# Attention and ternary MLP block on 8 cores: fp16 high parts of the probabilities from a second exponential, and a new order of the work on every engine

## The diff under test

`probs_high` no longer casts `probs`: it applies the exponential to the score bank a second time and writes the fp16 result. So it waits for the scores, not for the first exponential. The remainder then needs both results, and whoever overwrites a score bank now waits for both readers. Besides this, the order lists of TensorE, ScalarE, VectorE and GpSimd are rewritten from end to end; no product, size or transfer is added or removed. The last third of the lists (the MLP) is left out below; there the same calls are interleaved in another order.

```diff
@@ -298,6 +298,7 @@
                 nc.gpsimd.tensor_tensor(V_lo[:, :, :], V_pair[:, :, :], V_hi[:, :, :], ALU.subtract).then_inc(v_lo_set, 1)
 
             def probs_low(c, g):
+                pool.wait_ge(*exp_ready(c, g))
                 pool.wait_ge(*high_ready(c, g))
                 nc.gpsimd.tensor_tensor(p_lo[c][:, g, :], probs[c][:, g, :], p_hi[c][:, g, :], ALU.subtract
                                         ).then_inc(p_pool_lo_set[c], 1)
@@ -320,20 +321,19 @@
             chain(nc.gpsimd.tensor_tensor(mask4[:, :], kmask[:, 0:4], kmask[:, 4:8], ALU.add))
             selectors()
             inverse_deviation(0, 0, 0)
-            inverse_deviation(0, 0, 1)
             chain(nc.gpsimd.memset(ctx_left[:, :, :, LH:], 0.0))
             chain(nc.gpsimd.memset(KL_hi[:, :, LH:], 0.0))
             chain(nc.gpsimd.memset(KL_lo[:, :, LH:], 0.0))
+            inverse_deviation(0, 0, 1)
             chain(nc.gpsimd.memset(zeros[:, :], 0.0))
             assert done[0] == N_CONST["sel"], done
-            left_keys(KL_hi, kT_hi, kT_hi_set, kl_hi_set)
+            band(lmask[:, :].rearrange("p (s a) -> p s a", s=2), [[-P // 2, 2], [-NL, HQ]], [[P // 2, 2], [NL, HQ]], NL)
             inverse_deviation(0, 1, 0)
-            left_keys_for_maxima()
             inverse_deviation(0, 1, 1)
-            band(lmask[:, :].rearrange("p (s a) -> p s a", s=2), [[-P // 2, 2], [-NL, HQ]], [[P // 2, 2], [NL, HQ]], NL)
-            left_keys(KL_lo, kT_lo, kT_lo_set, kl_lo_set)
             band(pmask[:, :], [[-KP, 2]], [[KP, 2]], KP)
             assert done[0] == N_CONST["masks"], done
+            left_keys_for_maxima()
+            left_keys(KL_hi, kT_hi, kT_hi_set, kl_hi_set)
             pair_keys_low()
             values(0)
             pool.wait_ge(pool_chain, done[0])
@@ -341,8 +341,9 @@
                 chain(nc.gpsimd.tensor_copy(V[:, :, DH].rearrange("p (a b) -> p a b", b=b),
                                             mask[:, :].unsqueeze(1).broadcast_to([r, HEADS // b, b])))
             assert done[0] == N_CONST["V"], done
+            values_high_low()
+            left_keys(KL_lo, kT_lo, kT_lo_set, kl_lo_set)
             values(1)
-            values_high_low()
             probs_low(0, 0)
             probs_low(1, 0)
             inverse_deviation(1, 0, 0)
@@ -420,8 +421,8 @@
                 nc.scalar.activation(probs[c][:, g, :], s_bank[c][g], ACT.Exp).then_inc(exp_done[c], 1)
 
             def probs_high(c, g):
-                act.wait_ge(*exp_ready(c, g))
-                copy(p_hi[c][:, g, :], probs[c][:, g, :], p_act_hi_set[c])
+                act.wait_ge(sp_done[c], (KT - 1) * QUADS + g + 1)
+                nc.scalar.activation(p_hi[c][:, g, :], s_bank[c][g], ACT.Exp).then_inc(p_act_hi_set[c], 1)
 
             def output_T(c, j):
                 act.wait_ge(oT_done[c], j + 1)
@@ -457,11 +458,11 @@
 
             act.dma_start(ctx_s[:, :, :], ctx).then_inc(in_ctx, 16)
             context_rows()
+            first_tokens_T(0)
+            selectors_copy()
+            first_tokens_T(1)
+            first_queries_high(0)
             keys_T()
-            first_tokens_T(0)
-            first_tokens_T(1)
-            selectors_copy()
-            first_queries_high(0)
             first_queries_high(1)
             values_copy(0)
             second_tokens_T()
@@ -471,58 +472,58 @@
             maxima_T(0)
             weight_size(0, W1_s, in_w1, 1)
             exponentials(0, 0)
+            probs_high(0, 0)
             exponentials(0, 1)
-            probs_high(0, 0)
             probs_high(0, 1)
             exponentials(0, 2)
+            probs_high(0, 2)
             exponentials(0, 3)
+            probs_high(0, 3)
             exponentials(0, LEFT)
             maxima_T(1)
-            probs_high(0, 2)
-            probs_high(0, 3)
             exponentials(1, 0)
+            probs_high(1, 0)
             exponentials(1, 1)
             exponentials(1, 2)
-            probs_high(1, 0)
             exponentials(1, 3)
             probs_high(1, 1)
+            output_T(0, 0)
             probs_high(1, 2)
-            output_T(0, 0)
-            probs_high(1, 3)
             output_T(0, 1)
             gate_tanh()
+            probs_high(1, 3)
+            exponentials(1, LEFT)
             weight_size(1, W2_s, in_w2, 0)
-            exponentials(1, LEFT)
             weight_size(1, W2_s, in_w2, 1)
+            output_T(1, 0)
             gelu_table()
-            output_T(1, 0)
+            output_T(1, 1)
             x2_T(0)
-            output_T(1, 1)
             gelu(0, 0)
             gelu(0, 1)
+            gelu(0, 2)
             hidden_high(0, 0)
...
@@ -589,6 +590,7 @@
                 nc.vector.tensor_copy(p_hi[c][:, g, :], probs[c][:, g, :]).then_inc(p_dve_hi_set[c], 1)
 
             def probs_low(c, g):
+                dve.wait_ge(*exp_ready(c, g))
                 dve.wait_ge(*high_ready(c, g))
                 nc.vector.tensor_tensor(p_lo[c][:, g, :], probs[c][:, g, :], p_hi[c][:, g, :], ALU.subtract
                                         ).then_inc(p_dve_lo_set[c], 1)
@@ -653,31 +655,31 @@
 
             nc.vector.memset(warm[:, :], 0.0).then_inc(warm_set, 1)
             nc.vector.memset(ones[:, :], 1.0).then_inc(ones_set, 1)
-            nc.vector.memset(ones_h[:, :], 1.0).then_inc(ones_set, 1)
             statistics(0, 0, 0, x_s[0], in_x[0], 16)
             variance(0, 0, 0)
             statistics(0, 0, 1, x_s[0], in_x[0], 16)
+            nc.vector.memset(ones_h[:, :], 1.0).then_inc(ones_set, 1)
             variance(0, 0, 1)
             normalize(0, 0, 0, x_s[0], xn[0])
             normalize(0, 0, 1, x_s[0], xn[0])
-            keys_low()
-            pair_keys_high(0)
-            statistics(0, 1, 0, x_s[1], in_x[1], 16)
-            pair_keys_high(1)
-            variance(0, 1, 0)
-            pair_keys_high(2)
-            statistics(0, 1, 1, x_s[1], in_x[1], 16)
-            variance(0, 1, 1)
-            pair_keys_high(3)
-            first_queries_low(0)
             for c in range(HALVES):
                 nc.vector.memset(nm[c][:, :, :, :], 0.0).then_inc(nm_zero, 1)
+            statistics(0, 1, 0, x_s[1], in_x[1], 16)
+            statistics(0, 1, 1, x_s[1], in_x[1], 16)
+            variance(0, 1, 0)
+            first_queries_low(0)
+            pair_keys_high(0)
+            pair_keys_high(1)
+            pair_keys_high(2)
+            variance(0, 1, 1)
+            keys_low()
+            normalize(0, 1, 0, x_s[1], xn[1])
+            pair_keys_high(3)
             first_queries_low(1)
-            normalize(0, 1, 0, x_s[1], xn[1])
             normalize(0, 1, 1, x_s[1], xn[1])
             maxima(0, 0)
+            maxima(0, 1)
             leftover_maxima(0)
-            maxima(0, 1)
             all_maxima(0, 0)
             all_maxima(0, 1)
             second_queries_low()
@@ -685,51 +687,51 @@
             leftover_maxima(1)
             all_maxima(1, 0)
             maxima(1, 1)
+            probs_low(0, 1)
             all_maxima(1, 1)
-            probs_low(0, 1)
             probs_low(0, 2)
             probs_low(0, 3)
             weight_scale(0)
             nearest(0, W1_s, 0)
             head_outputs(0, 0)
             head_outputs(0, 1)
+            nearest(0, W1_s, 1)
             probs_low(1, 1)
             probs_low(1, 2)
             probs_low(1, 3)
             residual(0, 0)
+            residual(0, 1)
+            statistics(1, 0, 0, x2[0], x2_set[0], 1)
+            statistics(1, 0, 1, x2[0], x2_set[0], 2)
+            variance(1, 0, 0)
+            variance(1, 0, 1)
+            head_outputs(1, 0)
+            head_outputs(1, 1)
             ternary(0, W1_t, 0)
-            statistics(1, 0, 0, x2[0], x2_set[0], 1)
-            residual(0, 1)
-            variance(1, 0, 0)
-            statistics(1, 0, 1, x2[0], x2_set[0], 2)
-            nearest(0, W1_s, 1)
-            variance(1, 0, 1)
+            ternary(0, W1_t, 1)
             normalize(1, 0, 0, x2[0], x2n[0])
-            head_outputs(1, 0)
             normalize(1, 0, 1, x2[0], x2n[0])
-            ternary(0, W1_t, 1)
-            head_outputs(1, 1)
             weight_scale(1)
+            residual(1, 0)
+            statistics(1, 1, 0, x2[1], x2_set[1], 1)
             x2_low(0)
-            residual(1, 0)
-            nearest(1, W2_s, 0)
-            statistics(1, 1, 0, x2[1], x2_set[1], 1)
-            ternary(1, W2_t, 0)
             variance(1, 1, 0)
             residual(1, 1)
...
@@ -858,6 +860,7 @@
                 pe.wait_ge(mx_red[c], SUB)
                 if c:
                     pe.wait_ge(*exp_ready(0, 3))
+                    pe.wait_ge(*high_ready(0, 3))
                 for K, q in ((K_hi, q_hi), (K_lo, q_hi), (K_hi, q_lo)):
                     if q is q_lo:
                         pe.wait_ge(q_lo_set[c], (SUB, 1)[c])
@@ -925,9 +928,11 @@
 
                     if c == 0:
                         pe.wait_ge(*exp_ready(0, 1))
```

(131 more changed lines are left out.)

## The computation

```python
x = x + tanh(g_xattn) * attention(layernorm(x), ctx, ctx, Wq, Wk, Wv, Wo)   # 16 heads of 16, 77 keys, softmax
x = x + tanh(g_ffn) * mlp(layernorm(x), W1, b1, W2, b2)                     # 256 -> 1024 -> 256, exact gelu
# mlp: weights are ternary: clip(round(w / mean(|w|)), -1, 1)
# x (4, 1024, 256), ctx (4, 77, 256), all float32; queries: x, keys and values: ctx
```

## Where the time went without the edit

| | before |
|---|---|
| time, median of 2 runs | 54.26 us (54.05 to 54.46) |
| profiled execution | 53.89 us, span 52.2 us |
| spans of the cores | 51.7 to 52.2 us |
| granted TensorE clock | 0.985 to 1.000 of full |
| busy share TensorE / VectorE / ScalarE / GpSimd | 86% / 73% / 68% / 39% |
| chain that ended last: TensorE / VectorE / DMA | 49% / 23% / 12% of the span |

### Its profile

The page is one execution under the profiler, slowest core; times in us unless marked ns, Lnnn a source line. Parts: engine busy times, 40 slices in busy tenths (PEclk is TensorE's granted clock), DMA queues, the critical chain, the costliest instruction groups (busy, mean ns, idle before and its releaser), DMA issues.

```text
span 52.2 us, 1342 instructions; the slowest of 8 cores (51.7 to 52.2 us)
## 1 busy us (share of the span) xinstructions
PE 45.1 (86%) x466; PEld 37.5 (72%) x466; DVE 37.9 (73%) x93; ACT 35.6 (68%) x79; POOL 20.6 (39%) x59
## 2 busy tenths in 40 slices
PE   1999969599999983999999948999999999999700
PEld 1999859368876542888588946788878888888500
DVE  3008365999937999499999979999879609886610
ACT  0905169205679999999996995398989999950000
POOL 3754940888996053003400780005610694000000
PEclk9999999999999888999999999999999999999999
DMA  0596999989981000000000000000000000000442
GB/s 0 62 372 93 242 339 303 308 263 333 338 276 69 0 0 6 0 0 13 0 0 6 0 0 0 0 13 0 0 0 0 0 0 0 0 13 0 155 171 76
DMA packets 2023, 4.50 MB, mean 86 GB/s; under 512 B 224, under 2 KB 992, under 8 KB 1760
## 3 DMA queue, kind: packets, MB, share of 16 engines
q1 hardware_dynamic: 1872, 4.33, 27.7%
q10 hardware_dynamic: 144, 0.08, 0.9%
HBM read 3.89 MB, written 0.52 MB: 84 GB/s over the span
## 4 chain that ended last, share of the span: by engine, by line
PE 49%; DVE 23%; DMA 12%; issue 3%; POOL 2%; SPq 2%; ACT 2%; DVEq 1%
PE psum L983 13%; PE psum L1002 13%; DMA x_s<-x 12%; DVE p_lo L593 6%; PE psum L959 4%; PE psum L807 4%; PE psum L793 3%; DVE o_s L602 2%; DVE nm_pair L569 2%; POOL rstd L260 2%; PE psum L757 2%; PE psum L823 2%; DVE x L609 2%; PE psum L866 1%; DVE w_int L634 1%
## 5 line engine op out<-in xcount | busy, mean ns | idle before, releaser
L1002 PE MATMUL psum<-W_t,h_lo 128*128 128x256 f16 x32 | 7.3, 273 | 0.0
L1002 PE MATMUL psum<-W_t,h_hi 128*128 128x256 f16 x32 | 7.3, 272 | 0.0
L644 DVE TENSOR_TENSOR h_lo<-h_f,h_hi 128x512 f16<-128x512 f32 x8 | 5.9, 759 | 1.9 <-ACT h_hi L358 1.9
L451 ACT ACTIVATE h_f<-psum,small_s 128x256 f32<-128x256 f32 x16 | 6.8, 477 | 0.2 <-PE psum L983 0.2
L257 POOL TENSOR_TENSOR var_eps<-mean_var,eps 128x1 f32<-128x1 f32 x8 | 1.9, 233 | 11.0 <-DVE mean_var L536 11.0
L983 PE MATMUL psum<-x2T_lo,W_t 128*128 128x256 f16 x32 | 6.1, 273 | 0.0
L983 PE MATMUL psum<-x2T_hi,W_t 128*128 128x256 f16 x32 | 6.1, 273 | 0.0
L420 ACT ACTIVATE probs<-psum 128x512 f32<-128x512 f32 x10 | 5.4, 608 | 0.4 <-PE psum L902 0.4
L260 POOL TENSOR_TENSOR rstd<-var_eps,neg_half 128x1 f32<-128x1 f32 x8 | 5.1, 642 | 0.6
L744 PE MATMUL psum<-ones 128*128 128x128 f32 x20 | 4.3, 404 | 1.2 <-DVE ones L655 1.2
L744 PEld LDWEIGHTS psum<-ones 128*128 128x128 f32 x20 | 4.1, 314 | 1.2 <-DVE ones L655 1.2
(11 more groups left out here) (131 smaller groups left out, 118.4 us busy)
## 6 DMA issues: line engine op xcount, KB each, us to landing
W_s<-W SPq DMA_DIRECT2D x2, 1024.0 KB, 10.9
x_s<-x SPq DMA_DIRECT2D x2, 256.0 KB, 4.7
out<-y SPq DMA_DIRECT2D x4, 128.0 KB, 1.8
Wk_s<-Wk SPq DMA_DIRECT2D x1, 256.0 KB, 3.5
Wq_s<-Wq SPq DMA_DIRECT2D x1, 256.0 KB, 5.0
Wv_s<-Wv SPq DMA_DIRECT2D x1, 256.0 KB, 6.3
Wo_s<-Wo SPq DMA_DIRECT2D x1, 256.0 KB, 9.8
small_s<-small SPq DMA_DIRECT2D x1, 133.0 KB, 9.8
```

The lines of the kernel that those rows point to most:

```text
L451: nc.scalar.activation(h_f[c][:, f, :], f_bank[n % 3][:, 0:TOK], ACT.Gelu, bias=b1[:, f:f + 1]).then_inc(gelu_done, 1)
L644: nc.vector.tensor_tensor(h_lo[c][:, 2 * i:2 * i + 2, :], h_f[c][:, 2 * i:2 * i + 2, :], h_hi[c][:, 2 * i:2 * i + 2, :], ALU.subtract).the ...
L1002: ins = nc.tensor.matmul(y_bank[c][j][:, 0:D], part[c][:, f, cols], W2_t[:, f, :], start=(f == 0 and part is h_hi), stop=(f == FT - 1 and ...
```

## On the chip

Slower: a run takes 4.7% more time than it did.

| | before | after |
|---|---|---|
| time, median of all runs (lowest to highest) | 54.37 us (54.03 to 55.39, 10 runs) | 58.36 us (56.40 to 68.00, 11 runs) |
| ratio, with its 95% interval | | 1.047 (1.037 to 1.058) |
| profiled execution | 53.89 us, span 52.2 us | 58.16 us, span 56.4 us |
| spans of the cores | 51.7 to 52.2 us | 53.2 to 56.4 us |
| granted TensorE clock of the cores | 0.985 to 1.000 | 0.969 to 1.000 |

The change makes the kernel slower. The ratio compares only the fast executions of both kernels, of which the changed one had two in twelve (56.40 and 57.20 us; the profiled one is not among them), so it is smaller than the ratio of the two medians. In the one run of 68.00 us two cores had a mean granted clock of 0.68 and 0.67; no trace of it exists, and its cause is open.

What follows compares the result with a forecast made beforehand. Bound in turns by a chain of small steps, ScalarE and VectorE, then from the MLP nearly TensorE alone. Terms 0.9 + 1.1 - 0.7 - 0.9 + 0.2 gave about 0.6 us later: 54.8 us, between 53.3 and 56.1.

Steps and rivals of the forecast that it cites:

- the early output projection: Before the MLP: the whole output projection is done by then, taking about 0.9 us out of the stretch behind it.
- The second exponential itself costs nothing.: ScalarE's high parts: 608 against 645 ns for the cast, so eight save about 0.3 us of ScalarE.
- The key product moved into the chain delays the first exponential by 0.9 us, to 18.1 us.: At the start: keys behind the first query product, K_hi ready near 11.6 us, first exponential 0.9 us later.
- Alternating exponentials delays the second half, 1.1 us net.: In the middle: score banks need both readers, second half's remainders come about 2 us later; 1.1 us in the sum.
- The grouped residuals give back 0.7 us.: Ahead of the ternary weights: both residuals and statistics run earlier, giving back some 0.7 us.

## Looking back

### Why the prediction was wrong

The forecast was 54.8 us, slower by 0.6 us, with 56.1 us as its upper end and a chance of 0.28 for slower by over 2%. The direction was right, the size was not: the ratio is 1.047 (1.037 to 1.058), some 2.5 us. **Two losses add up. Every core is slower even at full clock, 53.4 us against 52.0 us in the median, above all because the second half's scores and exponentials come later (1.2 us more from the first exponential to the last high part). And TensorE runs part of the time at 1.2 GHz instead of 2.4 GHz on some cores, and the slowest of eight cores sets the time.** In each of the twelve executions the slowest core had a mean granted clock below 0.98. The places are the gap between the warm-up products and the first transposes, where the key product stood before, and the first products of probabilities and values, which wait 1.1 us for GpSimd's remainder. With both gaps filled by useless or earlier products the ratio was 1.027 (1.009 to 1.046), with 1 of 40 core readings below a mean clock of 0.98 instead of 43 of 96. So in the ratio the clock is about 1.1 us of the 2.5 us, with intervals that overlap; over all executions it is more, as the median of the slowest cores went from 56.6 us to 54.0 us. That filling a gap keeps the clock is shown best by a second pair of runs, in the first step below.

The step that failed is the one that is not in the sum: the forecast put the clock at nothing and gave no reason. What every core pays would have left the time inside its range, as it did with both gaps filled (55.76 us); the clock carried it out. In the sum itself the early output projection was priced with the wrong sign.

- **"The second exponential itself costs nothing."** Failed. Its own duration was forecast well, 621 ns against the cast's 645 ns. But it reads the score bank a second time, so the bank stays taken until the high part is done. With this part of the change alone, in the old orders, the second half's scores waited 1.5 us for it and the kernel took 1.068 (1.060 to 1.076) times as long. Some 1.7 us of that was the clock: with ten products of ones in the gap the ratio was 1.033 (1.026 to 1.039), and the readings below 0.98 fell from 32 of 32 to 5 of 40. The prediction did name the second reader of the banks, but priced it as a matter of the new order alone.
- **"The key product moved into the chain delays the first exponential by 0.9 us, to 18.1 us."** Failed in its mechanism. On a core that ran its queries at full rate the first exponential started 0.14 us later (17.31 us against 17.17 us); VectorE's slack took back more than was forecast. The gap that the key product left between the warm-up and the first transposes cost more: four of eight cores in the profiled execution ran their first queries at half rate and started their first exponential at 19.2 to 19.8 us. With the key product alone put back, all query products ran at full rate. With five more warm-up products instead they did too, but this did not bring the time down (ratio 1.054, 1.044 to 1.063). The length of the wait alone does not decide: TensorE waited 1.8, 1.4, 0.8 and 0.7 us for the first tokens on the four cores that ran at half rate, but also 1.2 and 0.8 us on two that did not. The old place only makes the loss rarer: in the profiled executions of all kernels 2 of 48 cores had it with the key product in front, 7 of 16 with it moved.
- **"Alternating exponentials delays the second half, 1.1 us net."** Right in size, in part by luck, as no row of before gave the 1.1 us. From the first exponential to the start of the last high part, before took 8.46 us (core 2) and the changed kernel 9.67 us (core 7), both at full clock: 1.21 us. ScalarE stood idle 0.84 us of it for the second half's scores.
- **"The grouped residuals give back 0.7 us."** Right in direction, about half in size: from that last high part to the first MLP product 7.80 us became 7.40 us, 0.4 us. The rest of the output projection lies in this stretch too, so the residuals' own share is not known.
- **"The output projection done early takes 0.9 us out of the stretch behind."** Failed, and the largest miss of the sum. From the first MLP product to the end, 18.57 us became 18.82 us, 0.25 us more. TensorE has four products of the projection fewer there (0.86 us) but now waits 0.8 us for low parts of the hidden layer, and ScalarE 1.4 us for the MLP's first sums. That the new MLP order is the reason was only read from the traces, not tried alone.

Between these two cores (core 2 before, core 7 after) the terms are 0.14 + 1.21 - 0.40 + 0.25 = 1.20 us, which is 53.2 us less 52.0 us. The forecast sum was 0.9 + 1.1 - 0.7 - 0.9 + 0.2 = 0.6 us: the start was put 0.76 us too high, which by luck covered most of the 1.15 us by which the projection was put too low. A hint of the clock was there: TensorE was without work for 1.0 us right ahead of the second half's scores already in the kernel before.

The two halves of the change also do not add: second exponential alone 1.068, new orders alone 1.090 (1.082 to 1.097), both 1.047. In the alternating order a cast must wait for the exponential that it reads, and a pair takes 1.16 us; two exponentials of the same bank take 0.97 us. And the new order gives TensorE products of probabilities and values to do while it waits for the bank, which the old order does not. How much each of these two makes was not measured.

### What to carry to other kernels

When an instruction is changed to read another buffer, cost the later release of that buffer first, and its own duration second: find who writes the buffer next and what that engine does meanwhile. Before moving a product out of a gap of TensorE, ask what else keeps TensorE at work there; a fill of products that compute nothing, placed in a wait that has to be, can be worth more than it costs (ratio 1.033 instead of 1.068 here); one that delayed the real work gained nothing (1.054 against 1.047). On a kernel of many cores look at all of them, and in more than one execution: a loss that hits one core of eight sets the time of all, and the profiled execution shows only one draw of it.

### What the runs showed of the hardware

- The granted clock fell to 0.50 although no single wait of TensorE in that stretch was longer than 1.5 us: with the second exponential alone TensorE worked 1.17 and then 0.33 of 2 us (core 3), in two waits of 1.3 and 1.5 us, and every core fell. On the profiled cores of before, with only the first of the two waits (1.0 us), none was granted less than 0.81 there. In the changed kernel, with one wait of 1.0 to 1.1 us, two of the eight profiled cores fell. The low clock lasted 3 to 7 us and went on when TensorE was busy again.
- Query products ran at about half rate (1.91 us for eight instead of 1.06 us) on cores 3 and 5 of the changed kernel while the granted clock of the window from 8 to 10 us read 1.00. These two cores had not yet reached the full rate, while two others had reached and lost it, and only those show it in the clock. At the start of a program the duration of a known product says more than that column.
- The same kernel lost its clock on some cores and not on others: 43 of 96 readings of the changed kernel were below 0.98, and in each of the twelve executions the slowest core was one of them.
- Two independent ScalarE instructions of 128x512 start 0.48 to 0.49 us apart, a dependent one 0.63 us after the one it reads. The Trainium skill says in "ScalarE: Activation LUTs", section "What ACT_TABLE_LOAD costs", that every function runs at one element per cycle and lane and that back-to-back ones overlap by about 93 ns; the trace agrees for the exponential against the cast (621 and 645 ns), and shows an overlap of about 0.11 us for the first independent ones (0.60 us long) and none for the dependent one.
